# Last batch's routing in two half batches, and a second bank for o in the first attention

## The edit

Batch 3 becomes two routing units of four tiles. The first is routed inside the attention, the second at the start of the feed-forward; each has rows of its own. In the first attention batch 2 is chosen one step earlier, its scatters are laid around GpSimd's other work, and the banks are split into two for o (4 and 5) and two for the small products (6 and 7). In the second attention the last batch takes the first half of the queries for all four head groups, then the second half, so that the first half's tokens are done early.

```diff
+        ROUTES = [(0, 0, TPB), (1, 0, TPB), (2, 0, TPB), (3, 0, GROUP), (3, GROUP, TPB)]
+        LATE = 3
+        UNIT_JOBS = {TPB: [("fx", 0), ("fx", 1), ("fa", 0), ("fa", 1), ("fa", 2), ("fc", 0)],
+                     GROUP: [("fx", 0), ("fa", 0), ("fa", 1), ("fc", 0)]}
...
+        for at, T in (("statistics", 28), ("roots", 29), ("normalise", 29), ("fx", 29), ("fa", 30), ("choose", 30), ("fc", 31)):
+            A_ROUTE[2, at] = T
+        for at, T in (("statistics", 32), ("roots", 32), ("normalise", 33), ("fx", 33), ("fa", 34), ("choose", 34), ("fc", 35)):
+            A_ROUTE[3, at] = T
...
         def a_bank(j):
-            return bank[5 + A_JOB[j] % 3]
+            return bank[6 + A_JOB[j] % 2]
...
-                if at is not None and at > GROUP:
-                    scatter(e, 0, j, at - GROUP - 1)
+                for part in range(3):
+                    for g in a_route(T, f"scatter{part}"):
+                        scatter(e, g, part, 3)
+                if T == CHUNKS + 1:
+                    scatter(e, 2, 0, TPB)
+            for part in (1, 2):
+                scatter(e, 2, part, TPB)
+            roots(e, LATE + 1)
+            for part in range(3, TPB):
+                scatter(e, 2, part, TPB)
+            scatter(e, LATE)
...
-                    e.activation(OT[:, :], bank[4], ACT.Copy).then_inc(a_ot, 1)
+                    e.activation(OT[:, :], bank[4 + (n - 1) % 2], ACT.Copy).then_inc(a_ot, 1)
...
         def a_values(e, T):
...
-            out = bank[4][:, P * k:P * k + P]
+            out = bank[4 + n % 2][:, P * k:P * k + P]
             if k == 0:
                 a_read(e, "v1", n)
-                if n:
-                    e.wait_ge(a_ot, n)
+                if n >= 2:
+                    e.wait_ge(a_ot, n - 1)
...
-            if A_JOB[j] >= 3:
-                a_read(e, *A_ORDER[A_JOB[j] - 3])
+            if A_JOB[j] >= 2:
+                a_read(e, *A_ORDER[A_JOB[j] - 2])
...
-                roots(e, self.k, BATCH - 1)
-                scatter(e, self.k, BATCH - 1)
+                for g in self.routes:
+                    scatter(e, g)
...
+        def turn(i, u):
+
+            return (u // 2, u % 2) if i < BATCH - 1 else (u % SLOTS, u // SLOTS)
...
+        ROUTED_LAST = {(2, 6): ("fx", 0), (3, 0): ("fx", 1), (3, 3): ("fa", 0), (3, 5): ("fa", 1), (3, 7): ("fa", 2), (4, 7): ("fc", 0)}
+        HALF = {(4, 3): ("at", 0), (4, 5): ("y", 0)}
+        HALF_ROUTED = {(5, 3): ("fx", 0), (5, 5): ("fa", 0), (5, 7): ("fa", 1), (6, 4): ("fc", 0)}
...
-        LASTJOBS = [("n", BATCH * HALVES - 1, 0), ("at", BATCH - 1, 0), ("at", BATCH - 1, 1), ("y", BATCH - 1, 0), ("y", BATCH - 1, 1)]
+        LASTJOBS = [("n", BATCH * HALVES - 1, 0), ("at", BATCH - 1, 1), ("y", BATCH - 1, 1)]
...
                 if i > 0:
-                    roots(e, 1, i - 1)
+                    roots(e, len(ROUTES) + i - 1)
+                if i == BATCH - 1:
+                    roots(e, len(ROUTES) + LATE)
...
+            scatter(e, len(ROUTES) + LATE)
+            roots(e, len(ROUTES) + LATE + 1)
```

More of the change, by code:

```diff
@@ L340, in build, with a_route @@
         w2f = nc.dram_tensor("w2f", [P, EXPERTS * FC, P], F32).ap()
[L342 to L351, removed]
+        A_ROUTE = {}
+        for g in range(2):
+            for at, T in (("statistics", 12), ("roots", 13), ("normalise", 13), ("fx", 13), ("fa", 14), ("choose", 15), ("fc", 16), ("scatter0", 17), ("scatter1", 18),
+                          ("scatter2", 19)):
+                A_ROUTE[g, at] = T + TPB * g
+        for at, T in (("statistics", 28), ("roots", 29), ("normalise", 29), ("fx", 29), ("fa", 30), ("choose", 30), ("fc", 31)):
+            A_ROUTE[2, at] = T
+        for at, T in (("statistics", 32), ("roots", 32), ("normalise", 33), ("fx", 33), ("fa", 34), ("choose", 34), ("fc", 35)):
+            A_ROUTE[3, at] = T
+        def a_route(T, at):
+            return [g for g in range(LATE + 1) if A_ROUTE.get((g, at)) == T]
         def a_jobs(T):
@@ L370, in a_jobs @@
                 jobs += [("a", n - 1)] * behind + [("g", n + 1)] * ahead
[L371 to L377, removed]
+            for kind in ("fx", "fa", "fc"):
+                for g in a_route(T, kind):
+                    jobs += [(kind, g, x) for what, x in UNIT_JOBS[size_of(g)] if what == kind]
             after = T - FIRST_STEP - EXP_STEPS
@@ L433, in attn_a_gpsimd @@
                 n, k = divmod(T, GROUP)
-                j, at = a_route(T)
-                if at == 1:
-                    roots(e, 0, j)
+                for g in a_route(T, "roots"):
+                    roots(e, g)
                 if k == 1 and n >= 1:
@@ L551, in attn_a_vector @@
                     v_steps.chain(e, e.tensor_copy(BASE[:, TPB, :], tab[:, T_BASE:T_BASE + EXPERTS]))
[L552 to L557, removed]
+                for g in a_route(T, "statistics"):
+                    route_statistics(e, g)
+                    route_variances(e, g)
+                for g in a_route(T, "normalise"):
+                    for half in range(size_of(g) // GROUP):
+                        route_normalise(e, g, half)
                 for job in a_jobs(T):
@@ L562, in attn_a_vector @@
                     a_statistics(e, n + 2)
-                if at == GROUP - 1:
-                    route_choose(e, 0, j)
+                for g in a_route(T, "choose"):
+                    route_choose(e, g)
         def a_statistics(e, n):
@@ L788, in build @@
         r_ranked = sem("r_rows_ready")
-        r_scattered = [sem(f"r_tokens_scattered{n}") for n in range(2)]
+        r_scattered = [sem(f"r_tokens_scattered{n}") for n in range(3)]
         r_kept = sem("r_abel_and_residual_ready")
@@ L792, in build @@
         r_read = sem("r_job_read")
[L794 to L806, removed]
-            pass_wait(e)
[L808 to L813, removed]
-                pass_wait(e)
[L815 to L825, removed]
+        def r_buffer(g):
+            return max(g % len(ROUTES) - LATE + 1, 0)
+        def r_rows(g, n):
+            return sum(2 * size_of(x) for x in range(g) if r_buffer(x) == n)
+        def rows_of(g):
+            return (XNR, XNR2, XNR3)[r_buffer(g)][:, :, :]
+        def places_of(g):
+            at = unit_of(g)[1]
+            return DI[:, min(r_buffer(g), 1), at:at + size_of(g), :]
@@ new lines, in tiles_of, with roots, scatter @@
+        def tiles_of(g):
+            i, a, z = unit_of(g)
+            return slice(i * TPB + a, i * TPB + z)
+        def roots(e, g):
+            e.wait_ge(r_stats, g + 1)
+            pass_wait(e)
+            e.tensor_tensor(RR[:, :, tiles_of(g)], VAR[:, :, 0:size_of(g)], half32[:, :, 0:size_of(g)], ALU.pow).then_inc(r_rstd, 1)
+        def scatter(e, g, part=0, parts=1):
+            n = size_of(g)
+            if not part:
+                e.wait_ge(r_ranked, g + 1)
+                pass_wait(e)
+            for t in range(n * part // parts, n * (part + 1) // parts):
+                for x in range(2):
+                    e.indirect_dma_start(out=routed, out_offset=bass.IndirectOffsetOnAxis(ap=places_of(g)[:, t, x:x + 1], axis=0),
+                                         in_=rows_of(g)[:, t, :], in_offset=None).then_inc(r_scattered[r_buffer(g)], 16)
@@ L826, in route_variances, with route_statistics @@
+        def route_statistics(e, g):
+            for t in range(size_of(g)):
+                v_steps.add(e.bn_stats(stats[:, t, :], X[:, tiles_of(g).start + t, :]))
+        def route_variances(e, g):
+            n = size_of(g)
             v_steps.settle(e)
             pass_wait(e)
-            for t in range(TPB):
+            for t in range(n):
                 v_steps.add(e.bn_aggr(FMV[:, t, :], stats[:, t, :]))
             v_steps.settle(e)
-            if m:
-                e.wait_ge(r_rstd, m)
@@ L851, in route_normalise, with normalised, route_tensor @@
+                ins = e.tensor_scalar(rows_of(g)[:, t, 0:P], X[:, at, :], MEAN[:, at:at + 1], RR[:, 1, at:at + 1], ALU.subtract, ALU.mult)
                 ins.then_inc(r_xn, 1) if t % GROUP == GROUP - 1 else v_steps.add(ins)
-        def route_tensor(e, k, i, j, b):
-            m = BATCH * k + i
+        def normalised(g):
+            return sum(size_of(x) // GROUP for x in range(g))
+        def route_tensor(e, g, j, b):
             kind, n = j
+            tiles = size_of(g)
             if kind == "fx":
-                e.wait_ge(r_xn, 2 * m + n + 1)
+                e.wait_ge(r_xn, normalised(g) + n + 1)
@@ L859, in route_tensor @@
                 for t in range(GROUP):
-                    last = e.transpose(b[:, t * P:(t + 1) * P], rows_of(m)[:, GROUP * n + t, 0:P], ident[:, :])
+                    last = e.transpose(b[:, t * P:(t + 1) * P], rows_of(g)[:, GROUP * n + t, 0:P], ident[:, :])
             elif kind == "fa":
-                for x, t in enumerate(range(3 * n, min(3 * n + 3, TPB))):
+                for x, t in enumerate(range(3 * n, min(3 * n + 3, tiles))):
```

(142 more changed lines are left out.)

106 lines of the change are left out of this document (56 added, 50 removed).

## What the kernel has to compute

```python
x = L0_attn_a_x                                   # 4 batches x 1024 tokens x 128
x = x + attn_a(layernorm(x))                      # chunked linear attention, 16 heads of 8, decay masks
x = x + ffn(layernorm(x))                         # routed feed-forward, below
x = x + attn_b(layernorm(x))                      # softmax attention, 16 heads, all 1024 keys
x = x + ffn(layernorm(x))                         # the same feed-forward again

def ffn(x):                                       # 8 experts, 2 of them for each token
    xn = layernorm(x) * ln_g + ln_b
    abel = gelu(xn @ abel_w + abel_b)
    tw, ti = top_k(xn @ gate_w + gate_b, 2); tw = softmax(tw)
    moe = sum over the two chosen experts of tw * (gelu(xn @ w1[e] + b1[e]) @ w2[e] + b2[e])
    nonabel = moe @ (expm(gens[0]) @ expm(gens[1]) @ expm(gens[2]))
    g = sigmoid(concat(abel, nonabel) @ mix_w + mix_b)
    return x + abel * (1 - g) + nonabel * g
```

## Baseline

| what | value |
|---|---|
| median of 3 runs | 1500.3 us (1498.91 to 1501.29) |
| the profiled execution, its own time | 1499.66 us |
| its span in the profile | 1497.8 us |
| first attention, then the seam to tiles | to 325.4 us, then tiles from 379.7 us |
| second seam: VectorE's last update of X to TensorE's first turn of a tile | 1213.3 to 1264.9 us |
| TensorE busy, granted clock, 50 to 90 us | 39.07 of 40 us, 0.98 |
| TensorE busy, granted clock, 250 to 290 us | 31.25 of 40 us, 0.84 |
| VectorE busy, 250 to 290 us | 26.53 of 40 us |
| TensorE, ScalarE busy in the last batch of the second attention, 1085 to 1212 us | 120.70 and 114.14 of 127 us |

### Its profile

The page is one execution under the profiler, slowest core; times in us unless marked ns, Lnnn a source line. Parts: engine busy times, 40 slices in busy tenths (PEclk is TensorE's granted clock), DMA queues, the critical chain, the costliest instruction groups (busy, mean ns, idle before and its releaser), DMA issues.

```text
span 1497.8 us, 26443 instructions
## 1 busy us (share of the span) xinstructions
PE 1113.7 (74%) x8288; PEld 647.0 (43%) x8289; DVE 697.9 (47%) x2057; ACT 829.5 (55%) x1198; POOL 444.8 (30%) x402
## 2 busy tenths in 40 slices
PE   3998878722799970359799989997999942999940
PEld 2565546521687760113233223322332321877730
DVE  2777767638222216725335635553543456212226
ACT  1232212141566641058799878987899961666621
POOL 2222353554244444301001103110400134344444
PEclk9999988865899995669999999999999975999975
DMA  7000000143333323421400220022000042333333
GB/s 217 2 2 1 9 23 9 51 146 110 110 120 126 117 89 109 140 104 47 153 3 1 99 101 26 6 99 102 31 1 1 7 163 93 123 116 120 123 103 109
DMA packets 87879, 116.55 MB, mean 78 GB/s; under 512 B 14016, under 2 KB 61920, under 8 KB 86816
## 3 DMA queue, kind: packets, MB, share of 16 engines
q1 hardware_dynamic: 74112, 89.21, 17.9%
q0 software_dynamic: 9088, 19.15, 3.8%
q10 hardware_dynamic: 4576, 6.84, 1.5%
HBM read 58.38 MB, written 41.14 MB: 66 GB/s over the span
## 4 chain that ended last, share of the span: by engine, by line
PE 44%; DVE 16%; issue 12%; ACT 7%; SPq 7%; DMA 6%; POOL 6%; DVEq 1%; ACTq 0%; POOLq 0%
PE pairC L1769 12%; ACT EX L1487 4%; PE pairC L1260 4%; POOL routed L817 4%; DMA WT<-W 3%; PE pairJ L1757 3%; PE pairA L1757 2%; PE pairB L1757 2%; PE pairA L1250 2%; SPq L985 2%; DVE PA L592 2%; PE pairJ L666 2%; SPq L986 2%; SPq L987 1%; ACT HT L1105 1%
## 5 line engine op out<-in xcount | busy, mean ns | idle before, releaser
L1769 PE MATMUL pairC<-EX,V9b 128*9 128x512 f32 x2048 | 275.9, 611 | 2.9 <-DVEq L1691 2.1
L1043 POOL DMA_INDIRECT placed<-YG,DTI x156 | 149.3, 957 | 221.0 <-DVE YG L1180 146.3
L817 POOL DMA_INDIRECT routed<-XNR,DI x128 | 129.4, 1011 | 256.1 <-DVE DI L923 220.2
L1487 ACT ACTIVATE EX<-pairA 128x1024 f32<-128x1024 f32 x171 | 179.9, 1052 | 24.8 <-DVE pairA L1650 13.8
L1487 ACT ACTIVATE EX<-pairJ 128x1024 f32<-128x1024 f32 x171 | 179.7, 1051 | 25.1 <-DVE pairJ L1650 12.7
L1487 ACT ACTIVATE EX<-pairB 128x1024 f32<-128x1024 f32 x170 | 178.7, 1051 | 23.8 <-DVE pairB L1650 14.8
L1260 PE MATMUL pairC<-w2r,HT 128*128 x1248 | 157.1, 279 | 16.7 <-ACT HT L1105 9.3
L1260 PEld LDWEIGHTS pairC<-w2r,HT 128*128 128x128 f32 x1248 | 147.5, 192 | 32.4 <-issue 31.0
L1105 ACT ACTIVATE HT<-pairA,WT 128x256 f32<-128x256 f32 x208 | 83.6, 472 | 57.7 <-PE pairA L1250 57.1
L1250 PE MATMUL pairA<-XGT,WT 128*128 128x256 f32 x416 | 103.8, 394 | 0.0
L1180 DVE TENSOR_TENSOR YG<-pairC,b2all 128x256 f32<-128x256 f32 x78 | 33.1, 425 | 140.7 <-issue 76.0
(11 more groups left out here) (359 smaller groups left out, 2101.0 us busy)
## 6 DMA issues: line engine op xcount, KB each, us to landing
WT<-W SPq DMA_DIRECT2D x78, 258.0 KB, 2.5
XG<-routed SPq DMA_DIRECT2D x78, 136.0 KB, 2.2
O<-placed SPq DMA_DIRECT2D x16, 512.0 KB, 4.3
QB<-spreadQ SPq DMA_DIRECT2D x16, 512.0 KB, 6.1
spreadQ<-QS SPq DMA_DIRECT2D x12, 512.0 KB, 5.1
KAb<-spreadK SPq DMA_DIRECT2D x12, 512.0 KB, 5.3
spreadK<-QS SPq DMA_DIRECT2D x9, 512.0 KB, 5.0
W<-in_w_dram SPq DMA_DIRECT2D x2, 2048.0 KB, 8.8
```

Of the source, the lines that this page charges most:

```text
L817: e.indirect_dma_start(out=routed, out_offset=bass.IndirectOffsetOnAxis(ap=DI[:, r_buffer(m), t, n:n + 1], axis=0), in_=rows_of(m)[:, t, : ...
L1043: e.indirect_dma_start(out=placed, out_offset=bass.IndirectOffsetOnAxis(ap=DTI[:, k, a:a + 1], axis=0), in_=YG[:, k, a, :], in_offset=None ...
L1487: e.activation(EX[:, N % 6, :], pairs3[N % 3][:, :], ACT.Exp).then_inc(b_exp, 1)
L1769: last = e.matmul(bank[6 + U % 2][PART * r:PART * r + D + 1, :], VB[:, i % 2, g, R * s + r, :], EX[:, (2 * T + r // 2) % 6, 512 * (r % 2): ...
```

## Timing with the edit

The kernel now needs 2.8% more time.

The changed kernel takes 1540.8 us (1540.03 to 1543.21 in 4 runs) against 1499.9 us before: the ratio is 1.0275 with a 95% interval of 1.0257 to 1.0292. It is 41 us slower, where 6 us faster was forecast.

The account below looks back on a forecast made before the run. It took the seams as wholly on the path, and TensorE and VectorE as waiting for each other in turn in the first attention. Sum: -16 - 9 + 19 = -6 us, giving 1494 us, range 1476 to 1512.

Parts of the forecast that it names:

- the halves: Batch 3 routed in halves: both seams shorten by 16 us and a net 9 us, 25 us together.
- The price of the two banks: First attention: jobs wait for the reader two before, 0.8 us in about 26 steps; 19 us lost by estimate.
- The second bank for o: First attention: frees little, since no row of TensorE's waits names that copy; no size given.
- The first seam: First attention to feed-forward: GpSimd's work unchanged, its 16.56 us idle time filled by scatters; about 16 us saved.
- the forecast relief of the last update of X: First attention's end: batch 2's scatters go after GpSimd's root for the last part's normalisation, not ten before; no separate size.
- The second seam: Second attention to feed-forward: 4 us from scatters, about 6 from half-size work, 1 from one transpose and product fewer.
- The second attention: Last batch of attention: the new half's jobs and its choices cost some 2 us.
- The other side that the prediction named: Attention and q-read steps lose about a microsecond, granted clock falls: 35 us, 1510 us; chance of slower 0.32.

Follow-up runs that it names:

- a variant with a wait of 1.22 us: Changed kernel with o in bank 4 alone, bank 5 for the key-value product, other small products alternating between banks 6 and 7: 1527.4 us, ratio 1.0188.

## Review

### Why the prediction was wrong

The main cause of the slowdown is the third bank taken from the small products of the first attention. With only that undone in the changed kernel it took 1486.3 us, 12 us less than the kernel before, which took 1498.5 us beside these variants; with only that done to the kernel before it took 1554.6 us. So the split costs 55 us, and the routing in halves, which the rest of the change is, gains 12 us. Together they make 43 us, the measured 41 us within the spread of the runs. The prediction had put the split at 19 us and the halves at 25 us: both terms were off, the split by 36 us and the halves by 13 us.

**The price of the two banks, the step that failed: right mechanism, a third of its size.** A small product writes a PSUM bank and may start only when the product that used the bank last has been read; with two banks that is the product two places before it. The prediction took 0.8 us, the wait of one product for one read, for about 26 steps, let the steps led by VectorE pay nothing, and put it at 19 us. The wait that it had priced did come, 0.68 us for the projection that makes k and v. Measured, though, the 31 steps between the masks of the first and the last chunk grew from 253.9 to 302.5 us, 1.57 us each, and the four lead-in steps and the start 6.1 us more. Three things were missed.

- A step with the matrix exponential holds four to nine of these products and several of them wait, not one: TensorE's list has 59 waits over the chunk steps where it had 19. The second squaring product of the exponential waits for VectorE's read of the key-value product, which stands behind 2.5 us of masks on VectorE (20.3 us in 17 waits); the product behind it waits for the read of the first squaring product, and so on down the step; after the step that makes q, the next key-value product waits for the fifth read of q on ScalarE (4.5 us in five waits). The scores of the next chunk stand behind all of them in TensorE's order, so VectorE gets its masks' input later: its wait for scores grew from 34.0 to 57.3 us. Neither engine got more instructions; each step became a longer round trip.
- The stretch had next to no slack. Over chunks 3 to 12 TensorE had been busy 62.35 of 64.66 us at a granted clock of 1.00, and those ten steps grew by 16.1 us, the same 1.6 us a step as where the idle time was larger.
- TensorE's busy time grew too, and the clock is a part of that. From chunk 3 to the last it was idle 27.8 us longer and busy 18.8 us longer. The granted clock went from 1.00 to 0.98 over the first ten of these steps and from 0.88 to 0.86 over the other eighteen; taken as a mix of the two levels, 2.4 and 1.2 GHz, that is 59.3 us at the lower one for 40.8 us. Work at the lower level takes twice its time (1.65 us for 0.83 us in the second squaring product), so the added 18.5 us cost about 9 us at most, by estimate, of the 46.6 us. The rest of the added busy time stands in steps at the full clock as well (the step of chunk 7 was busy 7.39 us for 6.91 us, with the same 77 products, at 1.00 both times); what makes it was not tried.

Where the clock falls is not explained by the wait alone. In the changed kernel the step of chunk 18 ran at 0.70 behind a wait of 1.98 us and grew by 4.4 us, and a variant with a wait of 1.22 us ran it at 1.00; but the kernel before waited 1.83 us in that step, for the same reader, and ran it at 1.00. The Trainium skill, "TensorE: Matmul & The Clock Gate", section "A second HAM failure mode: psum-queue depth-cycling", tells of small idle times between groups of matmuls that make the clock fall and rise. The changed kernel's step agrees with it, and the kernel before shows that one such idle time need not do it.

With the key-value product in a bank of its own and the other products still alternating between two, the kernel took 1527.4 us, 14 us less than with that bank idle (1541.7 us). Its waits for the key-value reader were gone, 21.5 us with that bank idle, but those for the readers of the exponential's products rose from 30.2 to 51.3 us. So the two waits trade against each other, and neither reader alone carries the loss; one rotation of the same three banks, in which both waits are short, took 1486.3 us.

The Trainium skill, "Perfetto Trace Analysis", section "Matmuls", says that independent groups of matmuls should rotate through different banks so that ScalarE or VectorE empties one while the next group runs. The trace agrees as far as it goes: here two banks rotate too, and cost 55 us against three, because the read two places back is often not done.

**The second bank for o: right.** The prediction gave it next to nothing because TensorE's waits named no copy of o. With o in one bank and the freed one idle the kernel took 1541.7 us, ratio 1.0285 (1.0247 to 1.0323), against 1.0275 (1.0257 to 1.0292). The same page of the Trainium skill, section "Matmul Optimizations", asks for all eight banks to be in use; here a kernel with seven in use in that stage is as fast as one with eight, and the measurement decides: what counts here is which products wait, not how many banks are named.

**The first seam: forecast 16 us, measured 7.** This step failed too. The prediction held GpSimd's work constant and took off the whole 16.56 us that it idled between the last roots and the scatters. That idle time did vanish, and the seam shrank by 9.1 us. But idle time came in elsewhere: with three banks restored GpSimd waited 5.95 us ahead of the last roots, while VectorE finished the attention, and 3.48 us ahead of the root for the last part's normalisation. That leaves 7.1 of the 16.56 us, and the seam and the attention's end together gave 6.9 us. Ten of batch 2's sixteen scatters stand behind the last roots in the new order, so that 26 scatters, 34.6 us of them, follow the roots where 16 did. (The prediction's 1.27 us a scatter is that of most; the sixteen took 22.3 us, 1.39 us each.) And the forecast relief of the last update of X did not come: its root was ready at 319.2 us, but the update began at 324.31 us, the same time as before, because the half batch's choice stood ahead of it on VectorE. The half batch's places behind it moved the attention's end 2.2 us later.

**The second seam: forecast 11 us, measured 9.4.** The reading that the copied biases, not the scatters, would release the tiles was right: the copy ended 24.9 us after the places, as forecast, and the first turn came after 25.0 us, for 29.2 us before. The half-size statistics, roots, products and choices ahead of the places gave 5.2 us where 7 us was forecast.

**The second attention: forecast 2 us more, measured 3.6.** From the first update of X in the third batch to the last update of all, VectorE took 121.1 us in the changed kernel and 121.0, 121.3 and 123.0 us in the three other kernels with halves, for 118.1 us in the kernel before and in the one with the banks alone. So the half batch's jobs and the new order of the last batch cost 3 to 5 us there, about twice the forecast, and take back a third to a half of what the second seam gives. The whole stage scatters by more than that from one profiled execution to the next: the same second attention took 609.8 us in the changed kernel and 613.0 us with three banks restored in the first. Which does it, the jobs or the order, was not tried apart.

**The other side that the prediction named** was this one, with a microsecond lost in every step and a lower clock, priced at 35 us and 1510 us: the right cause, again too small, as the steps lost 1.57 us each, and set beside 25 us for the halves, which gave 12.

### What to carry to other kernels

When products of one engine take a few buffers in turn, price a shorter rotation by walking one whole step of the trace: for each product take the end of the read two places back, push everything behind it, and carry the delay to what the other engine waits for; a single wait times the number of steps was a third of the truth here. In this kernel a buffer given where no wait in the trace names one gained nothing, and the one taken from the small products, whose readers they wait for, cost 55 us. Giving one slow product a buffer of its own can make the others run out of theirs sooner. When work is moved to fill an engine's idle time, write down the new program order of every engine at the seam, since idle time that is filled in one place can come back in another, and the chain can still run through what was put in front.

### What the runs showed of the hardware

In one step of the changed kernel the granted clock was 1.00 up to the end of a wait of 1.98 us and 0.50 for 6.57 us behind it. A wait of 1.97 or 1.98 us stood in steps at 0.70 in the two other kernels with two banks for all small products, at chunk 18 and at chunk 26 in each. Steps with waits of 0.99, 1.07 and 1.22 us in the same places stayed at 1.00, and so did one with 1.83 us, in the kernel before. So the longest of these waits and the lower clock came together in five steps of six, and no run here shows what else it takes. The indirect DMAs kept their pace in the timelines of the changed kernel, the kernel before and the variant with three banks restored: most took 0.96 us, with 0.30 us between two, and beside the pad stores at the start of a feed-forward some ran 1.2 to 2.0 us.
